# Sharing the last finishes of a quantised group convolution between engines, and saying each wait once

## What was changed

`LATE` names group 1 of each of the last two images (30 and 31). For these, ScalarE's `lift` reads the product from PSUM, adds a bias and cuts below zero into a ring slot that is out of use; GpSimd's `affine` of the group takes another bias, and GpSimd's `finish_late` adds the lifted tile to the image. VectorE no longer finishes them. In images 29 to 31 `finish(n, 1)` stands behind `cap(n + 1)`, where it is left at all. The wait for the affine goes from VectorE's `finish` to TensorE, ahead of the last matmul of the product. Waits that an earlier one on the same engine already implies are left out. The last image's groups are stored in the order 0, 2, 1, 3.

```diff
+    LATE = [(B - 2, 1), (B - 1, 1)]
+
+    def finals_until(n, g):
+        return G * n + g + 1 - sum(late <= (n, g) for late in LATE)
+
+    def lates_until(n, g):
+        return sum(late <= (n, g) for late in LATE)
...
             def store(n):
-                sync.wait_ge(final, G * n + G)
+                sync.wait_ge(final, finals_until(n, G - 1))
+                if lates_until(n, G - 1):
+                    sync.wait_ge(final_late, lates_until(n, G - 1))
...
-            for g in range(G):
+            for g in (0, 2, 1, 3):
                 o = output_group(g)
-                sync.wait_ge(final, G * (B - 1) + g + 1)
+                if (B - 1, g) in LATE:
+                    sync.wait_ge(final_late, lates_until(B - 1, g))
+                else:
+                    sync.wait_ge(final, finals_until(B - 1, g))
...
             def take_sum(n, g):
-                wait_image(act, n, g)
-                if n:
+                first = g == stats_on_dve(u)
+                if first or n < SINGLE:
+                    wait_image(act, n, g)
+                if first and n:
                     act.wait_ge(squared, squares_before(n))
-                if u >= 2:
+                if first and j == 0 and u >= 2:
...
             def quantise(n, g):
-                act.wait_ge(coef_done, u + 1)
-                if n >= 2:
+                if g == 0 and j == 0:
+                    act.wait_ge(coef_done, u + 1)
+                if g == 0 and n >= 2:
                     act.wait_ge(capped, n - 1)
...
+            def lift(n, g):
+                k, o = G * n + g, output_group(g)
+                act.wait_ge(multiplied, k + 1)
+                if (n, g) == LATE[0]:
+                    act.wait_ge(stored[B % RING], DMA * len(range(B % RING, B, RING)))
+                two = images[:, B % RING, n % 2].rearrange("p (h f) -> p h f", h=2)
+                nc.scalar.activation(two, prod[:, k % SETS, :, 0:HALF], ACT.Relu,
+                                     bias=coef_add[:, 1, 1, o:o + 1]).then_inc(lifted, 1)
...
                         image_squares(m)
+                    if n + 1 == LATE[0][0]:
+                        lift(*LATE[0])
                     for g in range(G - affine_on_act(n + 1), G):
                         affine(n + 1, g)
...
+            lift(*LATE[1])
...
             def affine(n, g):
-                pool.wait_ge(coef_done, u + 1)
...
+                bias = scaled[:, 1, 1] if (n, g) in LATE else coef[:, u % 2, 1, 1]
...
+            def finish_late(n, g):
+                o = output_group(g)
+                pool.wait_ge(lifted, lates_until(n, g))
+                pool.wait_ge(y_pool, y_pool_until(n - 1) + g + 1)
+                here = images[:, n % RING, o]
+                nc.gpsimd.tensor_tensor(here, here, images[:, B % RING, n % 2], ALU.add).then_inc(final_late, 1)
...
                 if n + 2 < B:
                     quantise(n + 2)
+                if n + 1 == LATE[0][0]:
+                    finish_late(*LATE[0])
+            finish_late(*LATE[1])
...
             def half_stats(n, g, h):
-                wait_image(dve, n, g)
-                if u >= 2:
+                if h == 0 and (g == 0 or n < SINGLE):
+                    wait_image(dve, n, g)
+                if (j, g, h) == (0, 0, 0) and u >= 2:
...
             def finish(n, g):
-                if g < G - affine_on_act(n):
-                    dve.wait_ge(y_pool, (y_pool_until(n - 1) if n else 0) + g + 1)
-                else:
-                    dve.wait_ge(y_act, y_act_until(n - 1) + g - (G - affine_on_act(n)) + 1)
                 dve.wait_ge(multiplied, k + 1)
...
                 finish(n, 0)
-                finish(n, 1)
+                if n < B - 3:
+                    finish(n, 1)
                 if n == 0:
                     rough_rstd(1)
                 if n + 1 < B:
                     cap(n + 1)
+                if n >= B - 3 and (n, 1) not in LATE:
+                    finish(n, 1)
                 finish(n, 2)
...
+            def wait_affine(n, g):
+                if g < G - affine_on_act(n):
+                    pe.wait_ge(y_pool, (y_pool_until(n - 1) if n else 0) + g + 1)
+                else:
+                    pe.wait_ge(y_act, y_act_until(n - 1) + g - (G - affine_on_act(n)) + 1)
+
             def multiply(n, g):
                 k = G * n + g
-                pe.wait_ge(capped, n + 1)
+                if g == 0:
+                    pe.wait_ge(capped, n + 1)
                 if k >= SETS:
-                    pe.wait_ge(final, k - SETS + 1)
+                    before = ((k - SETS) // G, (k - SETS) % G)
+                    if before in LATE:
+                        pe.wait_ge(lifted, lates_until(*before))
+                    else:
+                        pe.wait_ge(final, finals_until(*before))
                 for part in range(PARTS):
                     for h in range(2):
+                        if (part, h) == (PARTS - 1, 1) and (n, g) not in LATE:
+                            wait_affine(n, g)
                         done = nc.tensor.matmul(prod[:, k % SETS, h, 0:HALF], w_t[:, part, output_group(g)],
```

More of the change, by code:

```diff
@@ L177, in fused_norm_quantised_conv @@
         final = sem("final")
+        lifted = sem("lifted")
+        final_late = sem("final_late")
         block = ctx.enter_context(nc.Block())
@@ L410, in affine @@
                 here = images[:, n % RING, o]
+                bias = scaled[:, 1, 1] if (n, g) in LATE else coef[:, u % 2, 1, 1]
                 nc.gpsimd.tensor_scalar(here, here, coef[:, u % 2, 0, 1, G * j + o:G * j + o + 1],
-                                        coef[:, u % 2, 1, 1, G * j + o:G * j + o + 1], ALU.mult,
+                                        bias[:, G * j + o:G * j + o + 1], ALU.mult,
                                         ALU.add).then_inc(y_pool, 1)
@@ L416, in quantise @@
                 u, j = n // 2, n % 2
-                pool.wait_ge(coef_done, u + 1)
+                if j == 0:
+                    pool.wait_ge(coef_done, u + 1)
                 if n >= 2:
```

## What the kernel has to compute

```python
# x: (32, 512, 28, 28) f32; weight: (512, 128); 32 norm groups, 4 convolution groups
def _gn(v, G=32, eps=1e-05):
    g = v.reshape(B_, G, C_ // G, H_, W_)
    m = jnp.mean(g, axis=(2, 3, 4), keepdims=True)
    s = jnp.var(g, axis=(2, 3, 4), keepdims=True)
    return ((g - m) / jnp.sqrt(s + eps)).reshape(v.shape)

def _L0_conv_ref(x, ...):
    identity = x
    xg = x.reshape(B, G, Cg, H, W)[:, perm]          # perm: channel groups turned by one
    xa = jnp.clip((xg - lA) / (uA - lA), 0.0, 1.0)
    xa = ste_round(xa * 15) / 15
    wq = jnp.clip((weight - lW) / (uW - lW), 0.0, 1.0)
    wq = (ste_round(wq * 15) / 15 - 0.5) * 2.0
    y = jnp.einsum('bgihw,goi->bgohw', xa, wq.reshape(G, Cg, Cg)).reshape(B, C, H, W)
    inv = gamma / jnp.sqrt(running_var + 1e-5)
    y = jax.nn.relu(y * inv + (beta - running_mean * inv))
    return y + identity

out = x + _L0_conv_ref(_gn(x), ...)
```

## Where the time went without the edit

| what | before |
|---|---|
| median of 3 runs (lowest to highest) | 259.68 us (259.65 to 260.01) |
| the profiled execution: its own time, its span | 259.98 us, 258.3 us |
| VectorE busy | 229.5 us, 89% |
| ScalarE busy | 215.4 us, 83% |
| GpSimd busy | 213.5 us, 83% |
| TensorE busy | 190.6 us, 74% |
| moved by DMA | 103.28 MB, mean 400 GB/s |
| one finish on VectorE | 1020 ns, 128 of them |
| one affine on GpSimd | 1083 ns, 120 of them |
| stores on the ScalarE queue, issue to landing | 17.5 us, median of 30 |
| the chain that ended last, by engine | POOL 35%, DVE 21%, PE 20%, issue 17%, DMA 2% |

### Its profile

One profiled execution on the slowest core, in us unless ns is written; L12 is line 12 of the kernel. 1 busy time (PEld: TensorE's weight loads), 2 busy tenths in 40 slices (PEclk: granted clock), 3 DMA queues, 4 the chain that ended last, 5 costly groups with the idle time before them and its releaser, 6 DMA issues.

```text
span 258.3 us, 4030 instructions
## 1 busy us (share of the span) xinstructions
PE 190.6 (74%) x999; PEld 109.4 (42%) x999; DVE 229.5 (89%) x363; ACT 215.4 (83%) x394; POOL 213.5 (83%) x340
## 2 busy tenths in 40 slices
PE   1142995987788898668598787979966878998930
PEld 0132654553444555344364444454633535464410
DVE  2898698799999989999979999998999998999950
ACT  4338898889999998999978999989899997989600
POOL 6126869998999999899999999999989999989500
PEclk9999997699979779999859997986999995999995
DMA  6999999999999999999999999999999999999994
GB/s 216 394 413 411 409 407 410 415 415 419 416 417 415 413 416 417 413 417 418 412 417 417 416 418 417 412 415 416 415 417 417 416 413 408 402 399 393 381 385 158
DMA packets 34520, 103.28 MB, mean 400 GB/s; under 512 B 1202, under 2 KB 1730, under 8 KB 34498
## 3 DMA queue, kind: packets, MB, share of 16 engines
q1 hardware_dynamic: 18624, 54.86, 53.5%
q10 hardware_dynamic: 15874, 48.18, 46.8%
HBM read 51.65 MB, written 51.38 MB: 399 GB/s over the span
## 4 chain that ended last, share of the span: by engine, by line
POOL 35%; DVE 21%; PE 20%; issue 17%; DMA 2%; DVEq 1%; SPq 0%; POOLq 0%; ACT 0%
POOL images L411 17%; PE prod L594 14%; DVE images L482 9%; DVE stats L456 7%; POOL levels L421 6%; PE var_ps L584 5%; POOL dev L372 3%; DVE codes L471 3%; DMA images<-in_x 2%; POOL norm L399 1%; POOL dev L375 1%; POOL newt L395 1%; POOL scaled L401 1%; POOL newt L396 1%; POOL newt L397 1%
## 5 line engine op out<-in xcount | busy, mean ns | idle before, releaser
L594 PE MATMUL prod<-codes,w_t 128*128 128x392 bf16 x768 | 155.6, 357 | 18.1 <-DVE images L482 11.9
L482 DVE SCALAR_TENSOR_TENSOR images<-prod,floor,images 128x784 f32<-128x784 f32 x128 | 127.9, 1020 | 11.0 <-PE prod L594 10.8
L411 POOL TENSOR_SCALAR images<-images,coef 128x784 f32<-128x784 f32 x120 | 128.6, 1083 | 0.0
L594 PEld LDWEIGHTS prod<-codes,w_t 128*128 128x128 bf16 x768 | 76.4, 107 | 88.8 <-issue 43.1
L267 ACT ACTIVATE levels<-images,coef 128x784 int16<-128x784 f32 x95 | 91.5, 1028 | 0.4 <-POOL coef L403 0.4
L456 DVE BATCH_NORM_STATS2 stats<-images 128x6 f32<-128x392 f32 x136 | 68.9, 551 | 5.2 <-DMA images<-in_x 5.2
L240 ACT ACTIVATE unused<-images,sums 128x784 bf16<-128x784 f32 x60 | 56.1, 938 | 0.1
L234 ACT ACTIVATE unused<-images 128x784 bf16<-128x784 f32 x60 | 50.7, 846 | 6.2 <-DMA images<-in_x 5.1
L471 DVE TENSOR_SCALAR codes<-levels 128x3136 bf16<-128x3136 int16 x32 | 34.2, 1070 | 1.0 <-POOL levels L421 1.0
L421 POOL TENSOR_SCALAR levels<-images,coef 128x784 int16<-128x784 f32 x33 | 32.9, 997 | 0.1
L584 PE MATMUL var_ps<-dev,avg 128*128 128x8 f32 x128 | 21.9, 299 | 14.5 <-POOL dev L379 14.5
(11 more groups left out here) (66 smaller groups left out, 80.1 us busy)
## 6 DMA issues: line engine op xcount, KB each, us to landing
images<-in_x SPq DMA_DIRECT2D x30, 1568.0 KB, 13.2
out<-images ACTq DMA_DIRECT2D x30, 1568.0 KB, 17.5
images<-in_x SPq DMA_DIRECT2D x8, 392.0 KB, 6.6
out<-images SPq DMA_DIRECT2D x1, 1568.0 KB, 8.6
out<-images SPq DMA_DIRECT2D x4, 392.0 KB, 6.5
w_raw<-in_weight SPq DMA_DIRECT2D x1, 256.0 KB, 6.4
rows<-in_channel_params ACTq DMA_DIRECT2D x1, 8.0 KB, 2.4
limit_row<-in_limits ACTq DMA_DIRECT2D x1, 0.0 KB
```

What stands on the lines that cost most here:

```text
L411: nc.gpsimd.tensor_scalar(here, here, coef[:, u % 2, 0, 1, G * j + o:G * j + o + 1], coef[:, u % 2, 1, 1, G * j + o:G * j + o + 1], ALU.mu ...
L482: nc.vector.scalar_tensor_tensor(out=two, in0=prod[:, k % SETS, :, 0:HALF], scalar=floor[:, o:o + 1], in1=two, op0=ALU.max, op1=ALU.add).t ...
L594: done = nc.tensor.matmul(prod[:, k % SETS, h, 0:HALF], w_t[:, part, output_group(g)], codes[:, n % 2, g, h * HALF:(h + 1) * HALF], start= ...
```

## Timing with the edit

New time over old: 0.9956, so close to no change.

| kernel | median | runs | lowest to highest |
|---|---|---|---|
| before | 259.74 us | 14 | 259.51 to 261.27 us |
| after | 258.89 us | 14 | 258.29 to 259.75 us |

The ratio is 0.9956, with a 95% interval of 0.9942 to 0.9971: the change makes the kernel faster by about 0.4%, 0.85 us by the medians.

A forecast was written before the change was run, and what follows sets the result against it. The prediction took the kernel as bound by its DMA transfers nearly to the end: 259.68 us, minus 0.1 for a partly filled fall of the DMA share, gives 259.6 us, range 258.7 to 260.5.

The forecast's parts named there:

- Fewer waits buy nothing before about 235 us.: Up to about 235 us: transfers bind at DMA share 1.03, so fewer waits and a free VectorE slot gain nothing.
- What can be won is the fall: DMA share dropping to 0.94 around the last images: filling 244 to 248 us gains 0.35 us, with neighbours perhaps 0.6.
- The tail: Images 30 and 31: late affines delay products; last finish near 249.0 us against 248.74, so DMA engines are fed no earlier.
- The strongest other way: Lift holds up ScalarE's sequencer; image 29's store and image 30's finish slip a microsecond: 260.4 us; slower had chance 0.28.
- no change: Whole kernel: time the same as before, chance 0.38, against 0.34 for faster and 0.28 for slower.

The follow-up runs named there:

- TensorE's waits alone: Kernel before, with TensorE waiting once for an image's capping and not ahead of all four products: 260.52 us, ratio 1.0020.
- SyncE filled: Changed kernel with 60 long-satisfied waits put before each of SyncE's 20 waits for a free ring slot: 262.56 us, ratio 1.0115 to the kernel before.

## Looking back

### Why the prediction was wrong

The main cause of the measured outcome is the repeated waits that VectorE no longer makes. With them left out on VectorE alone, 98 instructions, the kernel took 258.62 us, ratio 0.9956 (0.9938 to 0.9973), which is the whole gain of the change (0.9956). With them left out on ScalarE or GpSimd alone the ratio was 0.9995 and 0.9998, no difference to be seen. With the late groups, the moved cappings and the new store order alone it was 1.0003.

How fewer waits shorten the kernel is in part inferred. Instructions are fetched by DMA. A fetch of 8 KB for VectorE, one for about 128 instructions, costs 0.86 us of one DMA engine in the trace, and the kernel ends when the last of its 16 DMA engines ends. That fetches can lengthen a kernel in this way was shown with SyncE: 600 more instructions there brought 5 more fetches and 3.7 to 4.1 us, at whose end one DMA engine worked alone for 4.8 us. That VectorE's own fetches set the end of the kernel was not shown. In the profiled execution of the kernel before, its last fetch fell on the DMA engine that ended next to last.

- **"Fewer waits buy nothing before about 235 us."** This is the step that failed. It was argued from a DMA share of 1.03 in mid-span: the transfers are the limit, so sequencers that have less to do can't matter. The first half is right and the conclusion is wrong: with all repeated waits left out and nothing else changed the kernel took 258.91 us, ratio 0.9971. What the step left out is that the sequencers' instructions are transfers too. The page before had them: 14 packets of 8 KB on queue 14, for 4030 instructions.
- **"What can be won is the fall", 0.35 to 0.6 us.** The fall of the DMA share at 240 to 248 us was read as time of the kernel. It is time of those DMA engines that end early. With the late groups and cappings alone the share at 244 to 248 us rose from 0.94 to 1.03 and the time was 259.80 us, ratio 1.0003; with ScalarE's waits left out it stood at 1.03 too, at 259.48 us and 0.9995. The prediction took 0.1 us off for it; no gain from it was measured.
- **The tail.** The prediction expected the lift to wait for its product, the affines behind it to be late, TensorE to wait for them, and VectorE's two saved finishes to be spent on that chain. All of it is in the trace after: ScalarE idle for 2.86 us ahead of the lift, TensorE 1.10 us behind the affines. The tail began sooner than in the profiled execution before, with TensorE's start of image 30 at 237.47 us and not 238.50, so the predicted times were some 0.8 to 1 us late: the lift was to end at 241.6 us and ended at 240.58, the last finish was to end near 249.0 us, behind the 248.74 of before, and ended at 248.18. Its verdict on the late groups and cappings, no gain, is what they gave by themselves: 1.0003 (0.9990 to 1.0016).
- **The strongest other way**, 260.4 us, was that the lift holds up ScalarE's sequencer and image 29's store slips by a microsecond. That store was issued at 239.67 us, as soon as the lift could start, and that was still earlier than the 240.35 us of before.
- **The time.** 259.6 us was predicted, most likely no change; 258.89 us was measured against 259.74 us. That the median lies inside the range of 258.7 to 260.5 us, near its lower end, is owed to the width of the range and not to the mechanism: there is a gain of 0.44% by the ratio, where no change had the best chance, and the gain comes from the term that the prediction put at nothing.

The Trainium skill's page "DMA: Bandwidth & Descriptors", section "Queues, rings and completion order", says that each DMA engine takes turns among the queue rows it has work for, with one row kept for the runtime's own transfers such as instruction refill, that one copy is split over up to 16 engines, and that copies therefore need not complete in the order of their issue. This case's trace agrees: queue 14's packets stretch the image packets beside them, the 16 completion marks of a store in the kernel before spread over up to 5 us, and image 28's store had its first mark at 240.76 us, ahead of the last of image 27's at 241.20 us. The page "Runtime: NRT & Kernel Launch", section "Instruction fetch mechanics", says that an engine's sequencer fetches its next block over a DMA queue of its own while it runs, and that the cost of crossing into a block is mostly hidden. This trace shows such a queue for TensorE alone (queue 8); the packets of VectorE, ScalarE, GpSimd and SyncE stand together under queue 14. What was not hidden here is the cost to the transfers beside it: 0.86 us of a DMA engine for one of VectorE's packets, 0.74 us for each of SyncE's.

What stays open. The trace names a packet's queue and not its DMA engine; which engine a fetch fell on is read from the 16 completion marks of each store, one from each DMA engine, and how far each lags behind the median mark. Two DMA engines compete for the last place. VectorE's last fetch in the kernel before fell on the one that ended next to last (2.22 us behind the median mark at image 27, where the last was 3.12 us behind), so that one fetch less on it would not by itself have shortened that execution. In the profiled execution of the changed kernel both lags are smaller, 0.85 and 1.73 us. Why the larger one fell too is not known, and each kernel has one trace. That 0.86 us for a fetch is near the 0.90 us by which the median fell with VectorE's waits alone may thus be chance in part. A kernel with VectorE's waits left out and as many other instructions put in their place would separate the fetches from everything else that the waits do; it was not run. Nor is it known why two of VectorE's fetches less (the changed kernel) give no more than one less, or why the kernel with TensorE's waits alone is slower.

### What to carry to other kernels

In a kernel whose DMA engines are all busy from end to end, look at which single one ends last (a row of slices at a sixteenth of the full rate), not at the mean share: the fall of the share ahead of it was idle time of the others here, and filling it gained nothing. In such a kernel each instruction has a price in bandwidth too, here 0.5 to 0.9 us of one DMA engine for about 128 of them, and a wait that an earlier one implies is an instruction. Whether that price is paid in time depends on which DMA engine the fetch falls on. Test each part of a change by itself before the credit is given: here the visible restructuring gave nothing, and 98 instructions fewer on one engine gave all.

### What the runs showed of the hardware

- An 8 KB instruction packet costs more than its own 309 ns: the image packets behind it took up to 427 ns in place of 124, in a pattern of its own for each sequencer (242, 427, 252 for VectorE; 231, 341, 229 for SyncE).
- With only stores under way, one DMA engine is slower than the rest: its completion marks in the kernel before are 4.2 us apart for a store that takes the others 4.0 us, so that its lag grows by 0.2 us with each image. In the kernel after, it grows by 0.15 to 0.2 us likewise.
- Instruction packets of different sequencers fall on different DMA engines: with SyncE filled it is this slower engine whose lag rose, to 5.85 us at image 27, while VectorE's packet at 216.1 us in the kernel before raised another engine's lag, from 1.47 to 2.22 us.
- Adding two tiles of 128x784 f32 took GpSimd 1.85 and 2.08 us, where a scaling of one such tile with two scalars took it 0.99 us.
- 1200 waits on SyncE, in rows of 60, show up as 600 instructions in the trace and brought 5 packets and not 9.
